# Selective scan: the sum of dt ahead of a tile's second y sum, the product of dt and u ahead of its first scan

**Profiler page.** The page is one execution under the profiler, slowest core; times in us unless marked ns, Lnnn a source line. Parts: engine busy times, 40 slices in busy tenths (PEclk is TensorE's granted clock), DMA queues, the critical chain, the costliest instruction groups (busy, mean ns, idle before and its releaser), DMA issues. The chain is left out here.

```text
span 1893.8 us, 26675 instructions
## 1 busy us (share of the span) xinstructions
PE 1448.6 (76%) x7872; PEld 992.5 (52%) x7873; DVE 1197.2 (63%) x1279; ACT 943.8 (50%) x1835; POOL 1193.9 (63%) x740
## 2 busy tenths in 40 slices
PE   7677767777754799999946777767767671999993
PEld 4333333333323699999834334334333241999991
DVE  2688888888867222222243888888888946444443
ACT  5777787787842111111135777887887730111112
POOL 0689999999970344444201999999999921445530
PEclk9888888888877799999968878888888875999995
DMA  2776776776638011101043776776676662111114
GB/s 100 167 161 143 156 164 142 157 163 151 152 103 352 28 37 38 37 33 39 26 131 78 165 163 143 159 165 139 161 164 145 134 253 71 44 44 50 48 38 158
DMA packets 76249, 227.32 MB, mean 120 GB/s; under 512 B 11952, under 2 KB 27696, under 8 KB 66736
## 3 DMA queue, kind: packets, MB, share of 16 engines
q1 hardware_dynamic: 67952, 204.27, 43.5%
q0 software_dynamic: 8256, 22.56, 3.6%
HBM read 187.78 MB, written 38.99 MB: 120 GB/s over the span
## 5 line engine op out<-in xcount | busy, mean ns | idle before, releaser
L628 DVE TENSOR_TENSOR_SCAN L_h<-ps,L_h 128x770 f32<-128x770 f32 x384 | 654.2, 1746 | 53.1 <-ACT ps L517 52.8
L695 POOL TENSOR_TENSOR L_h<-L_h,L_cbq 128x1536 f32<-128x1536 f32 x192 | 607.5, 3176 | 52.7 <-DVE L_h L628 52.6
L517 ACT ACTIVATE ps<-L_dwq,L_negA 128x384 f32<-128x384 f32 x768 | 413.4, 574 | 123.4 <-DVE L_h L628 110.5
L381 PE MATMUL ps<-L_h,same 128*32 128x384 f32 x1536 | 217.1, 590 | 222.9 <-POOL L_h L695 222.9
L704 POOL TENSOR_TENSOR L_h<-L_dwq,L_cbq 128x1536 f32<-128x1536 f32 x96 | 331.4, 3452 | 32.7 <-DMA L_cbq<-cb_rows 32.7
L615 DVE TENSOR_TENSOR L_h<-L_dwq,ps 128x1536 f32<-128x1536 f32 x96 | 167.2, 1742 | 50.0 <-DMA L_dwq<-dw_rows 44.0
L381 PEld LDWEIGHTS ps<-L_h,same 128*32 128x32 f32 x1536 | 40.3, 116 | 300.0 <-POOL L_h L695 264.1
L1157 ACT ACTIVATE L0e_hT<-ps 128x512 f32<-128x512 f32 x86 | 51.4, 597 | 266.9 <-PE ps L1124 266.9
L1174 DVE COPY Xn<-L_w 128x2048 f32 x86 | 107.4, 1250 | 116.5 <-PE ps L1124 108.6
L1124 PE MATMUL ps<-L0e_xT,Xn 128*128 128x128 f32 x1376 | 159.3, 277 | 2.8 <-DVE Xn L1174 2.8
L1124 PEld LDWEIGHTS ps<-L0e_xT,Xn 128*128 128x128 f32 x1376 | 159.0, 194 | 4.3 <-issue 3.2
(11 more groups left out here) (282 smaller groups left out, 2171.0 us busy)
## 6 DMA issues: line engine op xcount, KB each, us to landing
L_dwq<-dw_rows SPq DMA_DIRECT2D x192, 384.0 KB, 6.5
L_cbq<-cb_rows SPq DMA_DIRECT2D x192, 288.0 KB, 10.6
dw_rows<-L_dw SPq DMA_DIRECT2D x48, 384.0 KB, 2.3
L_w<-in_up SPq DMA_DIRECT2D x16, 1024.0 KB, 11.8
L_w<-in_down SPq DMA_DIRECT2D x8, 1024.0 KB, 26.6
tok_rows<-Xn SPq DMA_DIRECT2D x6, 768.0 KB, 11.8
L0s_got<-results SPq DMA_DIRECT2D x18, 256.0 KB, 2.9
L1s_got<-results SPq DMA_DIRECT2D x18, 256.0 KB, 3.5
```

The source lines that it names most:

```text
L381: mm = nc.tensor.matmul(y_ps[g * QW:(g + 1) * QW, :], same[:, 0:QW], hc[:, (k % 2) * Q + g, :], start=False, stop=(k == Q - 1))
L517: nc.scalar.activation(da(c), dwq[:, r, c % Q, 0, :], ACT.Exp, scale=negA[:, 0, c:c + 1]).then_inc(sem["da"], 1)
L628: nc.vector.tensor_tensor_scan(h_pair(r, j), da_pair(j), h_pair(r, j), 0.0, ALU.mult, ALU.add).then_inc(sem["scan"], 1)
L695: nc.gpsimd.tensor_tensor(hc[:, at:at + Q, :], driven(r, k), spread(cbq[:, r, k, :]), ALU.mult).then_inc(sem["hc"], 1)
```

**Timings so far.**

- time, median of 3: 1899.12 us (1897.02 to 1899.79)
- the profiled execution: 1895.75 us, span 1893.8 us
- busy, share of the span: TensorE 76%, VectorE 63%, ScalarE 50%, GpSimd 63%
- GpSimd, product with C (L695): 192 x 3176 ns, 4 per tile; idle before them 52.7 us, ended by VectorE's scan
- GpSimd, product with B (L704): 96 x 3452 ns, 2 per tile
- VectorE, scan (L628): 384 x 1746 ns, 8 per tile; idle before them 53.1 us, ended by ScalarE's decay
- VectorE, product with B (L615): 96 x 1742 ns, 2 per tile; idle before them 50.0 us, 44.0 of it ended by the transfer of dwq
- mean granted TensorE clock: 0.857

**Reference program.**

```python
x_dbl = einsum(u, x_proj_w)
dt, Bm, Cm = split(x_dbl, [DT_RANK, DT_RANK + D_STATE])
dt = softplus(einsum(dt, dt_proj_w) + dt_proj_b)
A = -exp(A_log)
def step(h, inputs):
    dt_t, B_t, C_t, u_t = inputs
    h = exp(dt_t[:, :, None] * A) * h + (dt_t * u_t)[:, :, None] * B_t[:, None, :]
    return h, einsum('bdn,bn->bd', h, C_t)
y = (ys + u * D) * silu(z)
return einsum(y, out_proj_w)
```

**Change tried.** On TensorE the additions of tile t + 2's softplus terms come ahead of tile t's second y sum instead of behind it. On VectorE the product of dt and u for tile t + 1 comes ahead of tile t's first scan instead of behind it.

```diff
@@ TensorE, tile
                 sum_y(t, r, 0)
                 if more:
                     spread_b(t + 1, 1 - r, 0)
-                sum_y(t, r, 1)
                 if more == 2:
                     add_relu(t + 2)
                     add_log(t + 2)
+                sum_y(t, r, 1)
                 if not first:
@@ VectorE, tile
             def tile(t, r, p, last):
+                if not last:
+                    times_u(t + 1, 1 - r, [(s_dw_row[r], 16 * (p + 1))])
                 for j in range(J):
                     scan(t, r, j)
-                    if j == 0 and not last:
-                        times_u(t + 1, 1 - r, [(s_dw_row[r], 16 * (p + 1))])
                     if j == 1:
```

**Outcome.** New time over old: 1.0091, so slower.

The changed kernel took 1914.96 us (median, 1912.68 to 1916.91) against 1898.07 us: a ratio of 1.0091, 95% interval 1.0071 to 1.0111, so 16.9 us slower. Its profiled execution took 1914.18 us, span 1912.1 us, 18.3 us more than before, at a mean granted clock of 0.887 against 0.857. From the first product of dt and u to the last gate the two layers take 521.2 and 520.2 us where they took 512.7 and 509.9: 18.8 us, so the Mamba blocks hold the whole difference.

What follows compares the result with a forecast made beforehand. The prediction took a loop through ScalarE, TensorE and VectorE, not GpSimd, as the bound. dt's copy 0.7 us earlier but the second scan 0.6 us later gave 0.4 to 0.6 us in 44 tiles, +22 us: 1921 us, range 1898 to 1933.

Steps and rivals of the forecast that it cites:

- The kernel is bound by the loop over softplus, dt and the scans, not by GpSimd: Loop through ScalarE, TensorE and VectorE sets the time; GpSimd's six operations, 19.6 us, fit in the tile's about 20.5 us.
- The three additions after the log run at half clock and dt is copied only 0.7 us earlier: On TensorE, three additions take 3 x 1.3 = 3.9 us from 325.35; ScalarE's copy comes at about 329.4, against 330.10.
- the clock to fall within the gap: TensorE idles 3.6 to 4 us before the log, about as long as the earlier 4.53 us gap, leaving half clock.
- VectorE's first scan, which filled the wait for dt, now waits for it: On VectorE, copy, product and first scan now follow 329.4 in turn; second scan at 332.3 against 331.69, 0.6 us later.
- The later y sum only makes GpSimd's last product wait, within its slack, so it adds nothing to the sum: On GpSimd, the last product waits for TensorE's later second y sum, within GpSimd's slack; no time was added for it.
- The sum, 0.4 to 0.6 us in 44 tiles, 22 us: Over the whole kernel, 0.4 to 0.6 us lost per tile in 44 tiles, +22 us; chance of slower 0.74.
- The way to the other side, that the clock stays up, 1857 us: On TensorE, early relu keeps additions at 1.9 us, not 3.9; some 1 us a tile saved; chance of faster 0.19.

**Why the prediction was right, and which of its steps was not.**

The forecast was 1921 us, slower, in a range of 1898 to 1933; the kernel took 1914.96 us against 1898.07.

**The cause.** A tile of the loop is 9.28 us from ScalarE's gate of u to the end of its log, then log to ScalarE's copy of dt (TensorE's additions lie there), then copy to the next gate. The change shortens log to copy by 0.86 us (4.70 to 3.84) and lengthens copy to gate by 1.43 us (6.53 to 7.96), so a tile goes from 20.51 to 21.08 us. It lengthens copy to gate on two ways that run side by side: VectorE's first scan now comes behind the product, and TensorE's second y sum behind the additions. And it shortens log to copy by so little because TensorE now starts the additions from an idle gap of 3.38 us: from their start to the copy the clock is at half for 3.2 of 3.8 us, where it was for 1.6 of 3.0 before, when the y sum and relu's addition ran just ahead of them. With the gap filled by matmuls that nobody reads the copy comes 2.33 us after the log, a tile takes 19.36 us, and the same two queue orders take 1844.25 us.

- *The kernel is bound by the loop over softplus, dt and the scans, not by GpSimd*: right. GpSimd's idle time ahead of its products with C rose from 52.7 to 72.3 us, but with four buffers in place of two, where it no longer waits for the y sum, the kernel took 1923.78 us and not less.
- *The three additions after the log run at half clock and dt is copied only 0.7 us earlier*: right, 0.86 us in the mean; in the tile shown the granted clock was 0.50 from 327.0 to 330.0 us. The Trainium skill, TensorE: Matmul & The Clock Gate, Part 1: The HAM clock gate, says that the throttled clock is the default and that activity releases it; the trace agrees, with the clock at 0.94 and then 1.00 from 330.0 us, after 3.4 us of additions. One detail held only in part: I expected the clock to fall within the gap, as in the kernel before. It did so in 13 of 30 tiles, up to 0.9 us ahead of the additions; in the others it fell as they started or up to 1.2 us later.
- *VectorE's first scan, which filled the wait for dt, now waits for it*: right that it does. VectorE stood 2.46 us ahead of the product, and with that half of the change alone (the product ahead of the first scan, TensorE's order as before) copy to gate took 7.75 us against 6.53. Wrong that this alone carries the loss. That half alone took 1892.04 us against 1894.65 (ratio 0.9986, 0.9970 to 1.0001): its tiles alternate between 21.4 to 21.8 us and 19.4 us, and in the short ones the clock was at 1.00 when the log came.
- *The later y sum only makes GpSimd's last product wait, within its slack, so it adds nothing to the sum*: this is the step that failed. The y sum has a cost, and it lies in TensorE's own queue, which I had not followed to the gates: the y sum stands between the additions and all that the gates wait for. With TensorE's half alone (the additions ahead of the y sum, VectorE as before) copy to gate took 7.88 us and the kernel 1906.41 us; with relu's addition alone moved, the y sum still ahead of the log, 6.58 us and 1887.55 us. Each half of the change lengthens one of the two ways from the copy to the gates by 1.2 to 1.35 us, so undoing one half leaves the gates nearly as late. Undoing VectorE's half won back a third of the loss (a ratio of 1.0063 to before in place of 1.0091); undoing TensorE's half won back all of it, by the short tiles with the clock up (log to copy 3.52 us in the mean) and not by earlier gates.
- *The sum, 0.4 to 0.6 us in 44 tiles, 22 us*: the mean of the tiles was 0.57 us, and the stretch of both layers grew by 18.8 us in the profiled executions; in the medians it was 16.9. The 44 tiles at 0.57 us would be 25 us; the first tiles of each layer, which lost nothing (311.2 us before, 310.8 after, for 15 of them), explain most of the difference. That the tile was sized right is in part luck: one of its two ways was missing from the sum, and it did not show since they are about equally long.
- *The way to the other side, that the clock stays up, 1857 us*: its condition did not come about, but the mechanism is real. With the gap filled the additions ran at full clock, and the kernel took 1844.25 us.

**What to carry to other kernels.**

Moving work out of the way of a result also moves the run of matmuls that brings TensorE's clock up. Before pulling a matmul away from ahead of a wait, look at the granted clock of what follows the wait, and at what fills the gap; a filled gap gained 71 us here, in the changed kernel, where the move alone lost 17. When a reordered operation lands behind a result, follow its own engine's queue on to the next operation that others wait for, as well as the engine that waits for it by semaphore. A growing idle time that equals the loss need not be its cause: give that engine its freedom and see whether the time falls.

**What the runs showed of the hardware that was not expected.**

- The granted clock fell at different points of the same pattern. In one tile of the changed kernel it was 1.00 through the whole gap before the log at 326.5 us and 0.50 from 327.0, with TensorE already at work; in 13 of 30 tiles it fell inside the gap. In the kernel before it was 1.00 at 320.0 us and 0.50 from 322.0, inside a gap that lasted to 324.33. From tile to tile of the changed kernel log to copy varied between 3.13 and 4.38 us for the same three additions.
- The tiles of one loop can settle into two kinds that alternate: with VectorE's half alone (the product ahead of the first scan, TensorE as before) every second tile had log to copy at 2.37 us and every other one at 4.4 to 5.1, tile after tile, in both layers.
- With 3.28 us of unread matmuls in the gap and 0.27 us of idle time behind them, the additions that followed ran at a granted clock of 1.00 (1237.5 to 1239.0 us).
